# Layer norms made one pass ahead, and output stores and a flag read moved forward, in a four-layer transformer kernel

### Which function is being tuned?

```python
x = x + memory(_layernorm(x))      # first layer: gradients of a two-layer net over all tokens, one AdamW step, then retrieval
x = x + experts(_layernorm(x))     # softmax gate over 8 experts
x = x + attention(_layernorm(x))   # 16 heads of 16, rotary positions
x = x + _layernorm(x) @ sign(weight).T

# the first layer's gradient
def loss_fn(ps):
    pred = _lmm(ps, kf)            # h = h + silu(h @ W + b), twice
    per_tok = jnp.mean((pred - vf) ** 2, axis=-1)
    return jnp.sum(per_tok * alr)
grads = jax.grad(loss_fn)(params)
```

### Which lines change?

The norms of pass n+1 are made at the start of pass n (those of pass 0 and pass 1 both at the start of pass 0); from pass 1's blocks on, a norm waits until TensorE has turned the block before it out of the same buffer. In the tail SyncE issues the stores of outputs 0 and 1 ahead of the last block's store and load of sums, and the wait for all stores comes behind the reading of the flag.

```diff
--- before.py
+++ after.py
@@ -562,6 +562,10 @@
                     load_x2(c)
                     load_sums(run, c)
 
+            def store_output(run, c):
+                sp.wait_ge(G["out"], run * NC + (c + 1))
+                sp.dma_start(x_rows(out[0], c), g_out[c % GC]).then_inc(g_stored[c % GC], 16)
+
             def last_layer(run):
                 sp.wait_ge(pv_s, (run + 1) * NG * NC * KT + 3)
                 sp.wait_ge(gx_in, run * 128 + 64)
@@ -571,14 +575,17 @@
                     load_x2(c)
                     if c < NC - 1:
                         load_sums(run, c)
+                for c in range(2):
+                    store_output(run, c)
                 if run == 0:
                     store_block(NG - 1, NG - 1, NC - 1)
                     sp.wait_ge(o_out, 32 * GH * (NG * NC + 1))
                 sp.wait_ge(G["op"], run * NC + 1)
                 load_sums(run, NC - 1)
-                for c in range(NC):
-                    sp.wait_ge(G["out"], run * NC + (c + 1))
-                    sp.dma_start(x_rows(out[0], c), g_out[c % GC]).then_inc(g_stored[c % GC], 16)
+                for c in range(2, NC):
+                    store_output(run, c)
+
+            def all_stored(run):
                 for j in range(GC):
                     sp.wait_ge(g_stored[j], (run + 1) * 32)
 
@@ -599,9 +606,12 @@
             last_layer(0)
             sp.wait_ge(flag_s, 1)
             with sp.If(sp.value_load(flag[0:1, 0:1], min_val=0, max_val=1) > 0):
+                all_stored(0)
                 exact_shift()
                 attention(1)
                 last_layer(1)
+                all_stored(1)
+            all_stored(0)
 
 
         @block.tensor
@@ -1301,11 +1311,21 @@
                     ins.then_inc(B[name], 1)
                     ready(name, j)
 
-                for j in range(2):
-                    dve.wait_ge(x_in[j], it * 16 + 16)
-                    layer_norm(B["ln"], it * 2 + j, j, [xin[j]], [xn[j]], B["xn"])
-                    ready("xn", j)
+                def norm(n, j):
+
+                    dve.wait_ge(x_in[j], n * 16 + 16)
+                    if n:
+                        dve.wait_ge(B["xT"], (n - 1) * 2 + (j + 1))
+                    layer_norm(B["ln"], n * 2 + j, j, [xin[j]], [xn[j]], B["xn"])
+                    dve.wait_ge(B["xn"], n * 2 + (j + 1))
                     dve.sem_inc(x_free, 1)
+
+                if it == 0:
+                    for j in range(2):
+                        norm(0, j)
+                if it < NC // 2 - 1:
+                    for j in range(2):
+                        norm(it + 1, j)
                 for n, s, b, banks in ((1, s1, "01", (2, 4)), (2, s2, "02", (4, 0))):
                     for j in range(2):
                         ready(f"s{n}", j)
```

### What did one profiled run look like?

How to read it: one execution, slowest core, us unless ns; L and a number is a source line. 1 busy time by engine, 2 the same in 40 slices (tenths; PEclk the granted TensorE clock), 3 DMA queues, 4 the chain that set the end, 5 groups by cost and what they waited for, 6 DMA issues and landing times.

```text
span 2767.2 us, 62924 instructions
## 1 busy us (share of the span) xinstructions
PE 2597.5 (94%) x27180; PEld 1079.7 (39%) x27180; DVE 2223.2 (80%) x4039; ACT 1971.2 (71%) x1568; POOL 181.1 (7%) x90
## 2 busy tenths in 40 slices
PE   6999889797877999999999999999999999999997
PEld 3555434343433333333333333333333333333346
DVE  4555667676767898899889988998899889988985
ACT  2222112121212999999999999999999999999972
POOL 2001102121303000000000000000000000000101
PEclk9999889898988999999999999999999999999999
DMA  4000101212114411121001111101022100000322
GB/s 125 31 31 21 33 26 52 90 56 82 66 57 69 114 25 19 35 48 23 12 12 34 38 19 34 25 15 21 19 48 38 19 12 17 16 11 12 103 81 81
DMA packets 101240, 115.35 MB, mean 42 GB/s; under 512 B 12553, under 2 KB 79379, under 8 KB 100883
## 3 DMA queue, kind: packets, MB, share of 16 engines
q1 hardware_dynamic: 99653, 110.21, 15.7%
q10 hardware_dynamic: 1302, 1.05, 0.1%
HBM read 68.78 MB, written 42.43 MB: 40 GB/s over the span
## 4 chain that ended last, share of the span: by engine, by line
PE 83%; DVE 11%; issue 2%; ACT 2%; DMA 1%; SPq 0%; DVEq 0%; ACTq 0%
PE ps L840 32%; PE ps L857 31%; PE ps L629 7%; PE ps L773 7%; PE ps L702 2%; PE ps L610 1%; DVE room L1486 1%; PE ps L967 1%; ACT room L1016 1%; DVE room L1315 1%; DVE ln_stats L1250 1%; PE ps L742 1%; PE ps L784 1%; DVE room L1271 1%; DVE room L1321 1%
## 5 line engine op out<-in xcount | busy, mean ns | idle before, releaser
L1146 ACT ACTIVATE room<-ps 128x1536 f32<-128x1536 f32 x1280 | 1758.5, 1456 | 23.0 <-PE ps L840 9.1
L840 PE MATMUL ps<-room 99*32 99x512 bf16 x16384 | 1070.2, 380 | 14.3 <-DMA room<-shq 14.0
L857 PE MATMUL ps<-room 128*32 128x512 f32 x8192 | 1059.2, 593 | 4.4 <-DVE room L1565 2.7
L840 PEld LDWEIGHTS ps<-room 99*32 99x32 bf16 x16384 | 386.5, 95 | 944.9 <-ACT room L1146 583.1
L1554 DVE SCALAR_TENSOR_TENSOR room<-room 128x512 f32<-128x512 f32 x1024 | 710.9, 694 | 35.0
L1016 ACT ACTIVATE room<-ps 128x1024 f32<-128x1024 f32 (+2 forms) x81 | 74.0, 933 | 472.7 <-PE ps L610 446.1
L857 PEld LDWEIGHTS ps<-room 128*32 128x32 f32 x8192 | 245.7, 110 | 218.8 <-DVE room L1565 3.2
L629 PE MATMUL ps<-room 128*128 128x512 f32 x640 | 300.1, 624 | 28.6 <-DVE room L1416 9.0
L1542 DVE TENSOR_SCALAR room<-ps 128x512 f32<-128x512 f32 x256 | 174.2, 681 | 95.4 <-PE ps L840 94.3
L773 PE MATMUL ps<-room 128*128 128x512 f32 x512 | 226.5, 600 | 6.6 <-DVE room L1471 6.6
L629 PEld LDWEIGHTS ps<-room 128*128 128x128 f32 x640 | 125.4, 201 | 187.6 <-issue 154.4
(11 more groups left out here) (153 smaller groups left out, 1322.8 us busy)
## 6 DMA issues: line engine op xcount, KB each, us to landing
room<-q_parts SPq DMA_DIRECT2D x192, 64.0 KB
room<-k_parts SPq DMA_DIRECT2D x24, 384.0 KB
room<-in_L_attn_x SPq DMA_DIRECT2D x16, 512.0 KB, 4.0
v_scratch<-room SPq DMA_DIRECT2D x8, 1024.0 KB, 5.1
room<-v_scratch SPq DMA_DIRECT2D x8, 1024.0 KB, 11.0
attn_scratch<-room SPq DMA_DIRECT2D x256, 32.0 KB, 1.7
room<-attn_scratch SPq DMA_DIRECT2D x16, 512.0 KB, 8.3
k_parts<-room SPq DMA_DIRECT2D x48, 128.0 KB, 3.5
```

The lines of the kernel that those rows point to most:

```text
L840: mm = pe.matmul(ps[VW * c:VW * (c + 1), bank, :], k_sb[par][0:QKROWS, h, keys], q_sb[j][0:QKROWS, h, :], start=True, stop=True)
L857: mm = pe.matmul(ps[VW * h:VW * (h + 1), ACC, :], v_sb[par][:, t, h * VW:(h + 1) * VW], prob[:, place(t * GH + h), :], start=(t == 0), sto ...
L1146: act.activation(prob[:, ring:ring + SIZE, :], ps[:, bank:bank + SIZE, :], ACT.Exp, scale=DK ** -0.5).then_inc(exp_s, 1)
```

### How long did it take before?

| | us |
|---|---|
| median of 3 runs | 2773.59 (2770.94 to 2774.68) |
| profiled execution, its own time | 2769.02 |
| its span | 2767.2 |
| TensorE (PE) busy | 2597.5 (94%) |
| VectorE (DVE) busy | 2223.2 (80%) |
| ScalarE (ACT) busy | 1971.2 (71%) |

### Did it help?

New time over old: 0.9959, so close to no change.

| | before | after |
|---|---|---|
| median, us | 2773.39 (6 runs, 2769.71 to 2774.68) | 2761.77 (6 runs, 2760.08 to 2762.84) |
| profiled execution, us | 2769.02 | 2761.53 |
| its span, us | 2767.2 | 2759.7 |

The ratio is 0.9959, with a 95% interval from 0.9948 to 0.9969: 11.6 us less.

The account below looks back on a forecast made before the run. The prediction took TensorE to set the gradient stage's pace and put the gain in the tail: 9.6 us, less perhaps 1 us, plus 1 to 2 us for the flag, about 10 us. It forecast 2763.5 us, between 2759.5 and 2768.

Parts of the forecast that it names:

- the norms, made a pass ahead, would return nothing in the gradient stage: Gradient stage: TensorE sets the pace and the norms already come 1.1 us early, so making them earlier gains nothing.
- they would cost nothing either: Gradient stage: the new wait ends by 105.93, two norms take 11.94 us, VectorE is not needed until 128.38; no cost.
- The term for the tail: Tail: early stores remove block 4's residual wait, saving 7.5 us of TensorE idling plus 2.1 us on 32 matmuls, 9.6 us.
- The deduction of 1 us: Tail: the last sums, now behind the early stores, may hold back 1 us of the 9.6 us gain.
- The term for the flag: Kernel end: reading the flag under the 3.0 us wait for the last stores returns 1 to 2 us, an estimate.
- the sum of about 10 us: Whole kernel: the total gain forecast from the tail and the flag, about 10 us.
- The way to the other side: Pass 0 and tail: late x makes norms delay the gated product 20 us, tail's wait passes to last sums; 2790 us; slower 0.02.

### Why was the prediction right, and which of its terms were off?

The main cause: the time fell from 2773.39 to 2761.77 us because the residual of block 4, in the tail, no longer waits for its output buffer, which is free only when output 0 has been stored. That wait was 10.34 us; through it TensorE stood idle for 7.51 us and then ran its next 16 matmuls at a mean granted clock of 0.67, in 5.5 us instead of 3.7. With the two early stores alone the kernel took 9.6 us less than before, and with eight output buffers and the old order of the transfers 10.2 us less; in both, as in the changed kernel, the stretch from the signs' product of blocks 2 and 3 to the last add fell from 43.80 to 34.15 us, to the hundredth. The second, smaller cause is the flag, read before the last stores have landed: 2.6 us of the end.

- That the norms, made a pass ahead, would return nothing in the gradient stage was right. In the second pass of the kernel before, their result was ready at 102.93 us and TensorE came for it only at 104.02, behind its own weight gradient. With the norms alone the kernel took 2774.37 us against 2773.19, a ratio of 1.0005 (0.9996 to 1.0014). VectorE's idle time was split in two (14.20 and 11.19 us), and a pass of TensorE kept its 75.5 to 75.8 us in the changed kernel. That they would cost nothing either is borne out by these passes; the times do not exclude a microsecond or so.
- The term for the tail, 7.5 us of TensorE's idle time plus 2.1 us of slow matmuls, was 9.6 us; measured 9.65 us, of which the faster matmuls gave 1.98 (9.26 to 7.28). It held since every later step of the tail hangs on these matmuls: the chain runs through TensorE from there to the last add.
- The deduction of 1 us, that the last block's sums (the attention's result, read back from memory) may hold back the matmuls, was wrong. The 32 matmuls ran through in 7.28 us, without a gap between those of block 6 and those of block 7, which need the last sums.
- The term for the flag, 1 to 2 us, was too small: it measured 2.6 us. With the flag alone moved, the stretch behind the last add fell from 7.35 to 4.73 us (in the changed kernel to 4.80), and the median by 1.7 us, with an interval that just reaches no change. The traces before had shown only the 3.0 us wait for the last store, not what the reading itself takes. The traces show that the span ended 4.0 us behind the last store's landing before, and 1.4 to 1.5 us behind it with the flag read ahead. Before, two packets that load instructions came behind the landing, at 2763.50 and 2765.40 us; with the flag alone moved, one comes ahead of it, at 2768.55, and one at 2769.10, about at the landing (2769.2). The Trainium skill, "Runtime: NRT & Kernel Launch", section "Instruction fetch mechanics", says that a taken branch whose target is not yet loaded fetches it by DMA before it goes on; packets that move with the branch agree with that. That they are SyncE's own fetches for this branch is not shown.
- The two terms that were off both lay on the low side, so the sum of about 10 us was short by 1.6 us of the 11.6, and the range from 2759.5 to 2768 held the time. (Tail and end of the profiles, 9.65 and 2.55 us, give 12.2 us, 0.6 more than the medians differ by.)
- The way to the other side was that in the first pass the x of the second lands so late that norms placed in front of the first gated product hold it back by 20 us, while the tail's wait passes to the last block's sums. Neither came about. The 32 matmuls did not wait for the sums, as said above. In the first pass of the changed kernel the first early norm began 0.22 us after the norm before it, VectorE was idle for 12.79 us behind the norms, and the gated product came at 52.91 us, against 52.60 before:

```profile
28.11 1.40 DVE L1260 BATCH_NORM_STATS2 ln_stats<-room 128x6 f32<-128x256 f32 x4 [0.22 <-DVE room L1281]
...
52.91 1.41 DVE L1335 SCALAR_TENSOR_TENSOR room<-ps,bcol,room 128x512 f32<-128x512 f32 x2 [12.79 <-ACT room L1061]
```

### What carries over to other kernels?

Work moved into an engine's idle stretch is worth only what another engine waited for it: read first whether the consumer came before or after the result was ready (here 1.1 us after). A buffer that is freed by a DMA is freed no earlier than that DMA's place in the issuing queue allows; a store that is ready but stands behind a wait for something else (here output 0 was ready at 2703.15 us and its store was issued at 2717.80) holds up whoever needs the buffer, and either an earlier place or another buffer (here both gave 34.15 us) removes it. A branch at the end of a program belongs under the landing of the last store, not behind it (here 2.6 us).

### What was not expected of the hardware?

Reading a flag and branching behind the last store cost 2.6 us of the end, with two lone packets that load instructions behind the store, at 2763.50 and 2765.40 us. And the first 16 matmuls after 7.5 us of idling took 5.5 us at a mean granted clock of 0.67, so that an idle stretch cost a quarter more than its own length (1.8 us on 7.5).
